# Two lanes of rows turned by one transpose, bank clearings shared by two engines, and jobs at other slots, in a four-layer attention tower

### What does this kernel compute?

```python
for i in range(L):                                  # L = 4, D = 192, H = 12, Dh = 16, F = 768
    q, k, v, c = (heads(x @ W[i] + b[i]) for W, b in ...)
    cn = jnp.linalg.norm(c, axis=-1, keepdims=True)
    s1 = 1.0 - jnp.einsum('bhld,bhrd->bhlr', c, c) / (cn * jnp.swapaxes(cn, -1, -2)) + eye
    s2 = jnp.einsum('bhld,bhrd->bhlr', q, k) * scale
    p = BETA * softmax(s1) + (1.0 - BETA) * softmax(s2)
    ctx = jnp.einsum('bhlr,bhrd->bhld', p, v)
    attn_out = layer_norm(ctx @ Wo[i] + bo[i] + x, g1[i], b1[i])
    h = gelu(attn_out @ Wi[i] + bi[i])
    x = layer_norm(h @ Wo2[i] + bo2[i] + attn_out, g2[i], b2[i])
```

### What does the change do?

The rows of ctx, of the input and of the middle norm are laid so that the two halves of the tokens stand side by side, 64 features each, and one transpose turns both into the two lanes. The input's load is cut in two, one for each half, with pieces of 64 features. The two banks of a pair (queries, keys, hidden) are cleared by VectorE and ScalarE, one each, and of the three banks of a turn ScalarE clears two and VectorE one. The scale of the queries goes into the exponential. Jobs lie at other slots, and GpSimd splits the queries' low part ahead of the first norm. The loop around `scores`, `maxima` and `values` is written otherwise, with the same order.

```diff
@@ -328,23 +328,21 @@
 MAX_JOINED_AT = {4: 0, 28: 1, 52: 2}
-MAX_TURNED_AT = {6: 0, 30: 1, 54: 2}
-CTX_TURNED_AT, MID_TURNED_AT = 4, 14
-PROJ_AT = {6: 0, 8: 1}
+MAX_TURNED_AT = {8: 0, 30: 1, 54: 2}
+CTX_TURNED_AT, MID_TURNED_AT = 6, 20
+PROJ_AT = {10: 0, 12: 1}
 PROJ_TILES = ((0, 1), (2,))
-HIDDEN_AT = {18: 0, 22: 1, 26: 2, 28: 3, 32: 4, 34: 5}
+HIDDEN_AT = {22: 0, 24: 1, 26: 2, 28: 3, 32: 4, 34: 5}
 GELU_AT = KINDS_SLOTS + 1
-MLP_OUT_AT = {40: 0, 44: 1, 46: 2, 50: 3, 52: 4, 58: 5}
-X_TURNED_AT, C_TURNED_AT = 10, 56
-QUERY_AT = {12: 0, 16: 1}
-KEY_AT = {20: 0, 24: 1}
+MLP_OUT_AT = {40: 0, 42: 1, 46: 2, 48: 3, 52: 4, 58: 5}
+X_TURNED_AT, C_TURNED_AT = 0, 56
+QUERY_AT = {2: 0, 4: 1}
+KEY_AT = {14: 0, 16: 1}
 CV_AT = {GELU_AT: range(T // 2)}
-Q_SPLIT_AT, K_SPLIT_AT, C_SPLIT_AT = 17, 25, 58
+Q_SPLIT_AT, K_SPLIT_AT, C_SPLIT_AT = 5, 17, 58
 SQUARES_AT = 43
-MOMENTS1_AT, NORM1_AT, MOMENTS2_AT, NORM2_AT = 9, 11, 60, 64
-V_PLACED_AT = {2: 2, 50: 0, 62: 1}
@@ -428,11 +426,12 @@
         featT = sb("featT", [2 * LANE, DC, HALF])
-        ctxt = sb("ctx", [P, T, D])
+        ctxt, mid = (sb(n, [P, T // 2, DC, 2 * LANE]) for n in ("ctx", "mid"))
         partial = sb("partial", [P, 3, GH * DH])
...
-        x_in = c_tok = sb("c_tok", [P, T, D])
+        c_tok = sb("c_tok", [P, T, D])
         v_next = sb("v_next", [P, T, D])
@@ -464,6 +463,7 @@
+        x_in = c_tok[:, :, :].rearrange("p t d -> p (t d)").rearrange("p (t c f) -> p t c f", c=DC, f=2 * LANE)
         opT_view = opT[0:DM, :].rearrange("p (m s) -> p m s", m=MT)
@@ -529,7 +529,10 @@
             def load_input(n):
-                sp.dma_start(x_in[:], state_d[slot_of_input(n)].rearrange("(p t) d -> p t d", t=T)).then_inc(x_loaded, 16)
+                rows = state_d[slot_of_input(n)].rearrange("(p l t) (c d) -> l p (t c) d", l=2, t=T // 2, d=LANE)
+                for half in range(2):
+                    sp.dma_start(x_in.rearrange("p t c f -> p (t c) f")[:, :, half * LANE:(half + 1) * LANE], rows[half]
+                                 ).then_inc(x_loaded, 16)
@@ -689,10 +692,8 @@
                     bank = take(name, n, c)
-                    for t in range(3):
-                        for half in range(2):
-                            last = mm(job_ps[half * LANE:(half + 1) * LANE, bank, t * P:(t + 1) * P],
-                                      src[:, half * 3 + t, c * LANE:(c + 1) * LANE], ident[0:P, 0:P])
+                    for t in range(T // 2):
+                        last = nc.tensor.transpose(job_ps[:, bank, t * P:(t + 1) * P], src[:, t, c, :], ident[0:P, 0:P])
                     done.add(last)
@@ -829,7 +830,7 @@
                     pe.wait_ge(normed1, T * (n + 1))
-                    turn_features("mid", n, x1)
+                    turn_features("mid", n, mid)
                 if at in HIDDEN_AT:
@@ -841,7 +842,7 @@
                 if at == X_TURNED_AT:
-                    pe.wait_ge(x_loaded, 16 * (n + 1))
+                    pe.wait_ge(x_loaded, 32 * (n + 1))
                     turn_features("x", n, x_in)
@@ -893,17 +896,22 @@
-                for c in range(DC):
+                for c in range(0, DC, 2):
                     bank = full(act, name, n, c)
...
-            def take_hidden(n, i):
-                m, half = divmod(i, 2)
-                bank = full(act, "hid", n, i)
-                nc.scalar.activation(hid[:, m, half * HALF:(half + 1) * HALF], job_ps[:, bank, 0:HALF], ACT.Identity,
+            def take_operand(name, n, m, bias):
+                bank = full(act, name, n, 2 * m + 1)
+                nc.scalar.activation(opT_view[:, m, HALF:S], job_ps[0:DM, bank, 0:HALF], ACT.Identity,
+                                     bias=bias[:, m:m + 1]).then_inc(bank_free[bank], 1)
+            def take_hidden(n, m):
+                bank = full(act, "hid", n, 2 * m + 1)
+                nc.scalar.activation(hid[:, m, HALF:S], job_ps[:, bank, 0:HALF], ACT.Identity,
                                      bias=bi_col[:, m:m + 1]).then_inc(bank_free[bank], 1)
@@ -925,10 +933,23 @@
                 if at in HIDDEN_AT:
-                    for half in range(2):
-                        take_hidden(n, 2 * HIDDEN_AT[at] + half)
-            copy_turned("x", 0, xT)
+                    take_hidden(n, HIDDEN_AT[at])
+            def projection(n, at):
+                if at == X_TURNED_AT:
+                    copy_turned("x", n, xT)
+                if at in QUERY_AT:
+                    if QUERY_AT[at] == 0 and n:
+                        act.wait_ge(low_ready, 3 * n)
+                    take_operand("q", n, QUERY_AT[at], bq_col)
+                if at in KEY_AT:
+                    if KEY_AT[at] == 0:
+                        act.wait_ge(low_ready, 3 * n + 1)
+                    take_operand("k", n, KEY_AT[at], bk_col)
+            for at in range(STEP_TILES):
+                projection(0, at)
             for n in range(STEPS):
@@ -942,14 +963,14 @@
                                                  score_ps[0:P, 2 * pair:2 * pair + 2, 0:HALF], ACT.Exp,
-                                                 scale=-1.0 if at < KINDS_SLOTS else 1.0).then_inc(exp_done, 1)
+                                                 scale=-1.0 if at < KINDS_SLOTS else DH ** -0.5).then_inc(exp_done, 1)
                         if at == first and at % T == 0 and tile:
...
                             tail(n - 1, at)
-                        if n + 1 < STEPS and at == X_TURNED_AT:
-                            copy_turned("x", n + 1, xT)
+                        if n + 1 < STEPS:
+                            projection(n + 1, at)
             copy_out(STEPS * STEP_SPANS - 1)
@@ -979,12 +1000,25 @@
-            def take_operand(name, n, i, bias, factor):
-                m, half = divmod(i, 2)
-                bank = full(dve, name, n, i)
-                nc.vector.tensor_scalar(opT_view[:, m, half * HALF:(half + 1) * HALF], job_ps[0:DM, bank, 0:HALF],
-                                        bias[:, m:m + 1], factor, ALU.add, ALU.mult).then_inc(bank_free[bank], 1)
+            def copy_turned(name, n, dst):
+                bank = full(dve, name, n, 1)
+                if name == "mid":
+                    nc.vector.tensor_scalar(dst[:, 1, :], job_ps[:, bank, 0:HALF], g1_col[:, 1:2], b1_col[:, 1:2],
+                                            ALU.mult, ALU.add).then_inc(bank_free[bank], 1)
+                else:
+                    nc.vector.tensor_copy(dst[:, 1, :], job_ps[:, bank, 0:HALF]).then_inc(bank_free[bank], 1)
+            def take_operand(name, n, m, bias):
+                bank = full(dve, name, n, 2 * m)
+                nc.vector.tensor_scalar(opT_view[:, m, 0:HALF], job_ps[0:DM, bank, 0:HALF], bias[:, m:m + 1], None, ALU.add
+                                        ).then_inc(bank_free[bank], 1)
+            def take_hidden(n, m):
+                bank = full(dve, "hid", n, 2 * m)
+                nc.vector.tensor_scalar(hid[:, m, 0:HALF], job_ps[:, bank, 0:HALF], bi_col[:, m:m + 1], None, ALU.add
+                                        ).then_inc(bank_free[bank], 1)
@@ -1030,14 +1064,15 @@
-            def take_rows(rows, bank, stats_ready):
+            def take_rows(rows, bank):
                 nc.vector.tensor_tensor(x1[:, rows, :],
...
                                         resid[:, rows, :], ALU.add).then_inc(bank_free[bank], 1)
-                dve.wait_ge(bank_free[bank], (stats_ready[1] // BANKS) + 1)
+            def row_stats(rows, stats_ready, *name):
+                freed(dve, *name)
                 for t in range(rows.start, rows.stop):
-                    nc.vector.bn_stats(stats[:, t, :], x1[:, t, :]).then_inc(stats_ready[0], 1)
+                    nc.vector.bn_stats(stats[:, t, :], x1[:, t, :]).then_inc(stats_ready, 1)
@@ -1085,35 +1120,44 @@
+                if at == CTX_TURNED_AT:
+                    copy_turned("ctx", n, featT)
                 if at in PROJ_AT:
...
                     tiles = PROJ_TILES[PROJ_AT[at]]
+                    halves = [slice(tiles[0] + 3 * half, tiles[-1] + 3 * half + 1) for half in range(2)]
                     for half in range(2):
-                        name = "proj", n, PROJ_AT[at], half
-                        take_rows(slice(tiles[0] + 3 * half, tiles[-1] + 3 * half + 1), full(dve, *name), (stats1, JOB[name]))
+                        take_rows(halves[half], full(dve, "proj", n, PROJ_AT[at], half))
+                    for half in range(2):
+                        row_stats(halves[half], stats1, "proj", n, PROJ_AT[at], half)
+                if at == MID_TURNED_AT:
+                    copy_turned("mid", n, featT)
+                if at in HIDDEN_AT:
+                    take_hidden(n, HIDDEN_AT[at])
                 if at in MLP_OUT_AT:
...
                         dve.wait_ge(resid_mid, n + 1)
-                    take_rows(slice(t, t + 1), full(dve, "mlp", n, t), (stats2, JOB["mlp", n, t]))
+                    take_rows(slice(t, t + 1), full(dve, "mlp", n, t))
```

(49 more changed lines are left out.)

### What did one profiled run look like?

The page is one execution under the profiler, slowest core; times in us unless marked ns, Lnnn a source line. Parts: engine busy times, 40 slices in busy tenths (PEclk is TensorE's granted clock), DMA queues, the critical chain, the costliest instruction groups (busy, mean ns, idle before and its releaser), DMA issues. The chain is left out here.

```text
span 6834.0 us, 122563 instructions
## 1 busy us (share of the span) xinstructions
PE 5770.4 (84%) x47453; PEld 3276.5 (48%) x47453; DVE 3830.5 (56%) x9094; ACT 3993.5 (58%) x5800; POOL 2048.0 (30%) x1574
## 2 busy tenths in 40 slices
PE   0488988888888888888888888888888888888699
PEld 0244455445545445444545444554445454444465
DVE  7565555555555555555555555555555555554244
ACT  0166666666666666666656666666666666666110
POOL 3222333323333233232333323323333332232200
PEclk9899999999999999999999999999999999999776
DMA  3533222333343322232343332223243333321101
GB/s 116 124 66 70 50 54 57 67 74 70 70 78 63 70 50 55 55 78 63 70 82 66 63 70 57 53 61 66 63 85 70 63 65 68 69 48 26 31 29 32
DMA packets 211808, 438.48 MB, mean 64 GB/s; under 512 B 56125, under 2 KB 80645, under 8 KB 211125
## 3 DMA queue, kind: packets, MB, share of 16 engines
q1 hardware_dynamic: 208181, 424.61, 29.9%
q0 software_dynamic: 3072, 6.30, 0.3%
HBM read 289.49 MB, written 139.02 MB: 63 GB/s over the span
## 5 line engine op out<-in xcount | busy, mean ns | idle before, releaser
L943 ACT ACTIVATE la_prob<-la_score 120x720 f32<-120x720 f32 x4608 | 3290.1, 773 | 1621.9 <-PE la_score L676 1618.0
L1052 DVE TENSOR_REDUCE la_neg_max<-la_job 120x1 f32<-120x360 f32 (+1 forms) x4608 | 2234.8, 523 | 1830.0 <-PE la_job L676 1817.1
L676 PE MATMUL la_out<-la_prob,la_v_aug 120*32 120x360 f32 (+1 forms) x18432 | 1642.3, 474 | 0.6 <-ACT la_prob L943 0.6
L676 PE MATMUL la_job<-la_k_stack,la_q_stack 48*120 48x360 f32 x4608 | 1008.1, 343 | 177.1 <-ACT la_hid L906 59.8
L676 PE MATMUL la_score<-la_c_stack,la_d_stack 48*120 48x360 f32 x4608 | 1052.6, 411 | 50.7 <-ACT la_prob L943 38.5
L676 PE MATMUL la_score<-la_q_stack,la_k_stack 50*120 50x360 f32 x4608 | 939.7, 393 | 118.4 <-ACT la_prob L943 101.3
L1217 POOL TENSOR_TENSOR la_part<-la_opT,la_part 96x1440 fp32r<-96x1440 f32 x96 | 312.1, 3251 | 1636.5 <-DVE la_part L995 1636.5
L676 PEld LDWEIGHTS la_out<-la_prob,la_v_aug 120*32 120x32 f32 (+1 forms) x18432 | 482.8, 109 | 653.0 <-issue 523.7
L676 PEld LDWEIGHTS la_score<-la_q_stack,la_k_stack 50*120 50x120 f32 x4608 | 431.2, 178 | 654.6 <-ACT la_prob L943 581.7
L676 PEld LDWEIGHTS la_job<-la_k_stack,la_q_stack 48*120 48x120 f32 x4608 | 555.8, 181 | 373.5 <-ACT la_hid L906 116.4
L676 PEld LDWEIGHTS la_score<-la_c_stack,la_d_stack 48*120 48x120 f32 x4608 | 475.5, 180 | 496.7 <-ACT la_prob L943 434.2
(11 more groups left out here) (164 smaller groups left out, 5390.9 us busy)
## 6 DMA issues: line engine op xcount, KB each, us to landing
parts_scratch<-la_part SPq DMA_DIRECT2D x192, 540.0 KB, 4.9
la_q_stack<-parts_scratch SPq DMA_DIRECT2D x576, 90.0 KB, 3.3
la_k_stack<-parts_scratch SPq DMA_DIRECT2D x576, 90.0 KB, 4.0
la_c_stack<-parts_scratch SPq DMA_DIRECT2D x576, 90.0 KB, 4.5
la_d_stack<-parts_scratch SPq DMA_DIRECT2D x576, 90.0 KB, 5.0
la_c_tok<-state_scratch SPq DMA_DIRECT2D x32, 540.0 KB, 9.2
la_resid<-state_scratch SPq DMA_DIRECT2D x32, 540.0 KB, 10.6
state_scratch<-la_x SPq DMA_DIRECT2D x32, 540.0 KB, 11.6
```

Source lines behind the costliest of these rows:

```text
L676: return nc.tensor.matmul(out, a, b, start=start, stop=stop)
L943: nc.scalar.activation(prob[:, at % 3, 2 * pair:2 * pair + 2, :], score_ps[0:P, 2 * pair:2 * pair + 2, 0:HALF], ACT.Exp, scale=-1.0 if at ...
L1052: nc.vector.tensor_reduce(neg_max[:, g, half, col:col + 1], keys, AX.XY, ALU.max, negate=True).then_inc(bank_free[bank], 1)
```

### How long did it take before?

| | before |
|---|---|
| time, median of 3 runs | 6831.54 us (6814.12 to 6834.12) |
| profiled execution: its time, span | 6835.73 us, 6834.0 us |
| TensorE matmul busy | 5770.4 us (84%) |
| TensorE weight load busy | 3276.5 us (48%) |
| VectorE busy | 3830.5 us (56%) |
| ScalarE busy | 3993.5 us (58%) |
| GpSimd busy | 2048.0 us (30%) |

### Faster or slower?

The kernel now needs 4.6% more time.

The changed kernel takes 7140.62 us (median of 4 runs, 7136.83 to 7150.51) against 6827.24 us (median of 4): 1.0464 of the time before, 95% interval 1.0444 to 1.0484, slower by 313 us. The profiled execution has a span of 7135.1 us. First, the engines' busy time from the page of the changed kernel.

What follows compares the result with a forecast made beforehand. The prediction took the order of TensorE's program to bound the layers. Losses of 17.3 us less savings of 9 us gave 8.3 us a step, times 31 about 255 us: 7080 us, range 6960 to 7170.

Steps and rivals of the forecast that it cites:

- that wait: Before the turn of the next input at slot 0: TensorE stands still 12.8 us in each of 31 steps.
- The pieces of 256 bytes: In the next input's load: cutting it into 256-byte pieces adds 2.5 us a step, an estimate.
- Slow matmuls behind the stop: On TensorE after it stands waiting for the next input: slower matmuls add 2 us a step.
- The net: Per step of the layers: losses of 17.3 us less savings of 9 us, leaving 8.3 us slower.
- the stop with all that hangs on it: At slot 0 of each step: standing still, the cut load and slow matmuls cost 17.3 us together.
- the sum of the savings: Per step of the layers: shorter waits and cheaper turns save 9 us in all.
- the term for shared clearings: Before the maxima: perhaps half of 164.9 us idle time in 30 steps goes, 2.7 us a step.
- The wait for ctx: On TensorE before the turn of ctx: a wait of 1.56 us a step goes.
- Turning ctx, the middle rows and the input: Three turns a step: nine transposes replace 36 half matmuls, saving 2.2 us; the slow ctx turn's end saves 1.25 us.
- The waits before the output projections: On TensorE before the output projections: some 1.3 us a step of waiting goes.

### Why was the prediction right, and where its sum was off?

The prediction said that the kernel would get slower, at 7080 us, because TensorE would stand before the turn of the next input, which had moved from slot 10 to slot 0 while its load stayed where it was. It took 7140.6 us, against 6827.2 us before.

- **The main cause is that wait, as forecast.** In the kernel before, the input was issued about 8 us after a step's start and landed 8.3 us later (9.2 in the median of all 32 loads), which slot 10, 31 us into the step, never noticed. In the changed kernel TensorE comes to slot 0 about 3 us into the step and stands for 13.8 us in each (401.4 us in 29 steps; forecast 12.8, and 2.5 for the pieces of the load). VectorE and ScalarE stand with it, for 15.3 and 14.4 us in one step of the trace, because jobs, maxima and scores all leave TensorE in one order. With the load moved ahead of 36 others in its queue, and every slot left as changed, the kernel took 6721.2 us: 419 us of loss were the order of that queue. The forecast read the 12.8 us a little short: 3308.10 us is the start of the scores behind a wait of 0.56 us, and the job of slot 0 comes up before that wait, which makes it 13.4 us by the same rows.
- **The pieces of 256 bytes were a small part.** The prediction had 2.5 us for them, an estimate with no measured number behind it. With the projections' new slots put into the kernel before, whose load is of whole rows, the wait was 13.1 us a step and the kernel took 7301.8 us, so the pieces are worth about 0.7 us by two kernels that differ in more than the load.
- **Slow matmuls behind the stop, forecast 2 us, measured 2.2.** From the turn to the scores behind the next values, the same work took 5.73 us behind the stop (3291.89 to 3297.62) and 3.54 us with the input loaded first (3248.32 to 3251.86). The windows view of the changed kernel (us, then busy us of each engine, granted clock, DMA share, GB/s) shows the clock:

```profile
3277.20:3291.80 14.60, 0.04 (x2) 0.00 (x0) 0.88 (x2) 1.22 (x2) 0.22 (x1) 0.62 1.11 159
3291.90:3297.60 5.70, 5.70 (x31) 3.04 (x31) 1.50 (x3) 2.37 (x4) 2.64 (x1) 0.50 1.03 238
3297.70:3310.00 12.30, 10.46 (x85) 5.55 (x87) 7.18 (x16) 6.84 (x10) 0.81 (x1) 1.00 0.20 32
```

  TensorE was granted half its clock, 1.2 GHz, for the 5.7 us behind the stop, and 2.4 GHz again from there. The Trainium skill, "TensorE: Matmul & The Clock Gate", section "HAM oscillation — how this bites in real kernels", describes this: a wait for a DMA in which the array idles, and cold matmuls behind it. The trace agrees, with 0.50 behind the stop.
- **The net came near in part by luck.** By the traces (means of 29 steps) a step of the layers takes 189.5 us before, 199.9 in the changed kernel, and 184.5 with the input loaded first. So the stop with all that hangs on it costs 15.4 us a step, where 17.3 were forecast, and the rest of the change saves 5.0 us, where 9 were. The two errors partly cancel: net 10.5 us a step against 8.3. Besides, the block of experts behind the layers, which the change leaves alone, took 408 us in the profiled execution after and 436 us in the one before.
- **The step that failed is the sum of the savings, and in it the term for shared clearings.** By totals the savings are 2.6 us a step with the projections put back at their old slots (6739.0 us) and 3.2 us with the input loaded first (6721.2 us), against 6821.0 us, over 31 steps. In the traces the steps are 2.9 and 5.0 us shorter; the totals hold the experts' spread besides, and the second of them one stop that is left in the first step. Term by term, the kernel before against the one with the input loaded first where nothing else is said, in some 30 steps each:
  - Two engines that clear the two PSUM banks of a pair, one each, were to halve the idle time before the maxima, for 2.7 us a step. It grew instead, from 164.9 to 200.4 us, a loss of 1.2 us a step; half of that, 17.6 us, is the wait for the turned maxima (24.1 to 41.7 us), one of whose slots moved too. A pair of products ends at one time and leaves one free bank of three; the first maximum takes that, and the second needs the first bank of the pair, as here in the kernel before:

```profile
3196.57 0.32 PE L676 MATMUL la_job<-la_k_stack,la_q_stack 48*120 48x360 f32 x1
3197.22 0.42 PE L676 MATMUL la_job<-la_k_stack,la_q_stack 48*120 48x360 f32 x1 [0.32 <-ACT la_hid L906]
```

  One clearing frees that bank, 557 ns on ScalarE or 593 ns on VectorE; sharing hastens only the other bank. With the projections at their old slots the kernel took 6739.0 us with sharing, and 6720.9 us with all clearings given back to single engines, and the idle time before the maxima was 173.2 and 153.6 us.
  - The wait for ctx, forecast at 1.56 us a step, did go: 46.6 us before, 0.0 in the changed kernel.
  - Turning ctx, the middle rows and the input was to save 2.2 us by transposes and 1.25 us by the end of slow matmuls behind the ctx wait; it saved 2.6 us. In some 30 steps the middle rows fell from 62.0 us to 40.1 and ctx from 86.5 to 44.9 in the changed kernel, the input from 59.9 to 44.8 with the projections at their old slots; in the changed kernel the input's turn stayed at 59.8 us, being behind the stop. The turn of ctx that the forecast went by, 3.32 us, was slower than the mean of 2.9. The Trainium skill, "Perfetto Trace Analysis", section "Transposes", advises to transpose with the transpose and not with a standard matmul; the traces agree, 1.3 to 1.5 us for nine transposes against 2.07 us for 36 half matmuls, though the nine also take 128 columns at once where the 36 took 64, and no run separates the two. The kernel before, for these turns and the next point:

```profile
L676 PE MATMUL la_job<-la_wo,la_featT 64*120 64x192 f32 x1080 | 110.6, 348 | 72.3 <-DMA la_bi_col<-in_L_attn_bi_dram 34.3 <-DVE la_maxT L1072 27.3 <-DVE la_neg_max L1052 10.6
...
L676 PE MATMUL la_job<-la_ident,la_x 120*64 120x120 f32 x1080 | 62.0, 268 | 2.2
L676 PE MATMUL la_job<-la_ident,la_c_tok 120*64 120x120 f32 x1044 | 59.9, 269 | 0.0
```

  - The waits before the output projections fell from 72.3 to 34.2 us, the 1.3 us a step that were forecast.
  - These four come to 4.3 us. Not forecast: the scores' waits for the exponentials fell from 126.3 to 88.3 us, 1.3 us a step, and the clustering scores' waits for their loads rose from 1.1 to 22.0 us, 0.7 us a step. With the projections at their old slots the waits for the exponentials stayed as they were, 125.4 us; why is not shown.

### What carries over to other kernels?

Before a job is moved to an earlier slot, follow its input back through the queue that issues it: the landing time says how early the job may stand; here one load moved ahead of 36 others was worth 419 us. Where three buffers rotate in a fixed order, find the one buffer that the next job waits for, since clearing its neighbour sooner gains nothing. Where a change touches one stage, compare that stage by the traces and not only the totals: here the untouched experts alone took 408 to 444 us, a spread wider than several of the effects.

### What was not expected of the hardware?

The load of 540 KB in whole rows landed 9.2 us after its issue in the kernel before (median of 32 loads, 5.3 to 12.7) and 8.8 us with the projections at the new slots there. As two loads of 270 KB in pieces of 256 bytes, both had landed 9.7 us after the first was issued in the changed kernel (median of 32 pairs), and 9.6 us when they were issued ahead of the stack loads instead of behind them (then 4 us to issue the two, in place of 1). For pieces eighteen times smaller that is 0.5 to 0.9 us more, well inside the scatter of a single kernel.

The experts' 1180 matmuls were granted a mean clock of 0.68 before, 0.74 in the changed kernel and 0.67 with the input loaded first, for 436, 408 and 444 us; nothing recorded here shows what sets it.
